# A ternary layer that passes two tiles together over its weights, with the weight sums made in the mamba scans

### What does this kernel compute?

```python
# layer 0, mixer (mamba): D_INNER 2048, 32 heads, state 64, convolution of 4
xn = x * rsqrt(mean(x * x) + EPS) * norm_scale
gate, ssm_in, dt_raw, B, C = split(xn @ w_in)
h = silu(conv_bias + sum(conv_weight[k] * xp[:, k:k + T] for k in range(4)))
dt = softplus(dt_raw + dt_bias)
A_bar = exp(-exp(A_log) * dt)
states = scan(a_r * b_l + b_r) over (A_bar, B * dt * h)
y = einsum(states, C) * silu(gate)
return x + y @ w_out

# layer 0, feed-forward: FF = 4096, weights made ternary by their own mean
def _ternary(w):
    scale = max(mean(abs(w)), 1e-8)
    return clip(round(w / scale), -1, 1)
h = gelu(einsum('bsd,fd->bsf', x, _ternary(W1)) + b1)
out = einsum('bsf,df->bsd', h, _ternary(W2)) + b2

# layer 1: gated linear attention, then a gated feed-forward (not touched)
```

### Which lines change?

In phase B two tiles pass together over the 32 units, twice, in place of four passes of one tile. The units are taken in a new order: up for the first half of the hidden channels (8 units), down from that half (8), then the same for the second half; the down products of a half are added to the activations at once. Both tiles of a pass are normed before it: tiles 0 and 1 ahead of the first unit, tiles 2 and 3 near the end of the first pass. ScalarE and VectorE make units six ahead of TensorE. The casts of phase C's weights are issued in the second pass.

In phase A the pieces get two buffers of their own (other buffers are put over each other in their place), and the sums are made where the scan runs: ten pieces of a tile in its scan, six after its gates.

```diff
-    ws = [V.sb(f"ws{i}", [128, 1024], F32) for i in range(3)]
+    ws = [P.sb(f"ws{i}", [128, 1024], F32) for i in range(2)]
+    cvt = eb
...
+    rms, var = t1
...
+    def load_piece(e, k):
+        if k >= 2:
+            e.wait_ge(S["a_ws"], k - 1)
+        e.dma_start(ws[k % 2][:], G["B_piece"](k)).then_inc(S["d_s%d" % (k % 2)], 16)
+    AFTER_SCAN = {38: 10, 40: 11, 44: 12, 46: 13, 48: 14, 49: 15}
...
-                if i > 0 and u in range(2, 18, 2):
-                    load_piece(e, i - 1, 16 * (i - 1) + 8 + (u - 2) // 2)
-                if u >= 42:
-                    for k in ([16 * i + u - 42] if i + 1 < ntiles else [48 + 2 * (u - 42), 49 + 2 * (u - 42)]):
-                        load_piece(e, i, k)
+                if u in (29, 30):
+                    load_piece(e, 16 * i + u - 29)
+                if u == 32:
+                    for k in range(2, 10):
+                        load_piece(e, 16 * i + k)
+                if u in AFTER_SCAN:
+                    load_piece(e, 16 * i + AFTER_SCAN[u])
...
-                if i > 0 and c % 2 == 1:
-                    sum_piece(e, 16 * (i - 1) + 8 + c // 2)
...
                     state_cast(e, i, m // 8)
+                if m % 3 == 0 and m > 0:
+                    sum_piece(e, 16 * i + m // 3 - 1)
...
-            for k in range(16 * i, 16 * i + (8 if i + 1 < ntiles else 16)):
+            for k in range(16 * i + 10, 16 * i + 16):
                 sum_piece(e, k)
```

The core of phase B, ScalarE, VectorE and TensorE:

```diff
     def act(e):
...
+        for i in range(2):
+            norm_tile(e, i)
...
+        for n in range(LEAD):
+            signs(e, n)
+        for p in range(2):
+            for r in range(32):
+                kind, h, k = place(r)
+                if p == 0 and r + LEAD < 32:
+                    signs(e, r + LEAD)
+                if kind == "up":
+                    for g in range(4 * k, 4 * k + 4):
+                        fc = 16 * h + g // 2
+                        e.wait_ge(S["p_h"], 64 * p + 32 * h + g + 1)
+                        e.activation(hb[:, g * TILE:(g + 1) * TILE], pkm[(96 * p + 48 * h + g) % 6][:, 0:TILE], AF.Gelu,
+                                     bias=sb1[:, fc:fc + 1]).then_inc(S["a_h"], 1)
+                if p == 0 and r == 25:
+                    for i in range(2, 4):
+                        norm_tile(e, i)
...
     def dve(e):
...
+        for i in range(2):
+            norm_dve(e, S, i, xr, L, xn[i], None)
         e.wait_ge(S["d_ini"], 32)
+        for n in range(LEAD):
+            ternary(e, n)
+        for p in range(2):
+            for r in range(32):
+                if r >= 2:
+                    add_down(e, p, r - 2)
+                if p == 0 and r + LEAD < 32:
+                    ternary(e, r + LEAD)
+                if p == 0 and r in (28, 30):
+                    i = r // 2 - 12
+                    norm_dve(e, S, i, xr, L, xn[i % 2], (S["p_h"], 64))
+            add_down(e, p, 30)
+            add_down(e, p, 31)
...
     def pe(e):
...
+        for p in range(2):
+            for r in range(32):
...
+                if kind == "up":
+                    for g in range(4 * k, 4 * k + 4):
+                        b, a = g // 2 % 2, g % 2
+                        if r == 0 and b == 0:
+                            e.wait_ge(S["v_xn"], 16 * (2 * p + a + 1))
+                        bank_free(e, base + g)
+                        for c in range(KC):
+                            op = e.matmul(pkm[(base + g) % 6][:, 0:TILE],
+                                          ring[n % NS][:, b * 1024 + c * 128:b * 1024 + (c + 1) * 128],
+                                          xn[a][:, c * TILE:(c + 1) * TILE], start=(c == 0), stop=(c == KC - 1))
+                        op.then_inc(S["p_h"], 1)
+                else:
+                    for a in range(2):
+                        g = 32 + 2 * k + a
+                        bank_free(e, base + g)
+                        for f in range(16):
...
+                            op = e.matmul(pkm[(base + g) % 6][:, 0:TILE], ring[n % NS][:, f * 128:(f + 1) * 128],
+                                          hb[:, (2 * f + a) * TILE:(2 * f + a + 1) * TILE],
+                                          start=(f == 0), stop=(f == 15))
+                        op.then_inc(S["p_o"], 1)
+                if p == 0 and r in (26, 29):
+                    norm_pe(e, S, 2 + (r - 26) // 3, L)
```

More of the change, by code:

```diff
@@ L87, in phase_A @@
     mean = P.sb("mean", [128, TILE], F32)
-    var = P.sb("var", [128, TILE], F32)
     rstd = P.sb("rstd", [128, TILE], F32)
-    rms = P.sb("rms", [128, TILE], F32)
     ptmp = [P.sb(f"ptmp{i}", [128, TILE], F32) for i in range(2)]
@@ L93, in phase_A @@
     halo = P.sb("halo", [128, 64], BF16)
-    cvt = [P.sb(f"cvt{i}", [128, TILE], F32) for i in range(2)]
+    ws = [P.sb(f"ws{i}", [128, 1024], F32) for i in range(2)]
     hb = P.sb("hb", [128, 16 * TILE], BF16)
@@ L123, in phase_A @@
     epsr = P.sb("epsr", [128, 1], F32)
[L126 to L131, removed]
-    ws = [V.sb(f"ws{i}", [128, 1024], F32) for i in range(3)]
+    X2 = P.sb("X2", [128, DI], BF16)
+    CE = [P.sb(f"CE{i}", [128, TILE], BF16) for i in range(4)]
+    eb = [P.sb(f"eb{i}", [128, TILE], F32) for i in range(2)]
+    cvt = eb
     U = Scope(nc, main, "pAu_")
@@ L160, in phase_A @@
                "p_pj a_pj a_cx v_cv a_cv a_dt v_dt p_ms v_ms a_bt p_gt a_gt p_hT v_X v_X2 p_sU v_st a_sb g_dec "
-               "d_s0 d_s1 d_s2 a_ws p_E a_E v_M p_y a_y g_CE v_yg p_w p_o v_o")
+               "d_s0 d_s1 a_ws p_E a_E v_M p_y a_y g_CE v_yg p_w p_o v_o")
     G["ring"] = [S["d_w%d" % k] for k in range(NS)], 16 * NU * ntiles // NS
[L165 to L172, removed]
+    def load_piece(e, k):
[3 more added lines that the diff above has]
+    AFTER_SCAN = {38: 10, 40: 11, 44: 12, 46: 13, 48: 14, 49: 15}
     def x_tile(i, c):
@@ L263, in sum_piece @@
     def sum_piece(e, k):
-        e.wait_ge(S["d_s%d" % (k % 3)], 16 * (k // 3 + 1))
-        e.activation(ws[k % 3][:], ws[k % 3][:], AF.Abs,
+        e.wait_ge(S["d_s%d" % (k % 2)], 16 * (k // 2 + 1))
+        e.activation(ws[k % 2][:], ws[k % 2][:], AF.Abs,
                      accum_out=G["acc"][:, k:k + 1]).then_inc(S["a_ws"], 1)
@@ L285, in exp_L @@
         n = 16 * i + p
-        if p == 0 and i > 0:
-            e.wait_ge(S["a_ws"], 16 * i)
         e.wait_ge(S["p_E"], 48 * i + nth_eL(p) + 1)
@@ L499, in x_decayed @@
             e.wait_ge(S["p_sU"], n)
-        if n > 0 and q == 0 and hh == 0:
-            e.wait_ge(S["a_ws"], 16 * i)
         ed = msb[:, 128 + q * 32 + 16 * hh:128 + q * 32 + 16 * hh + 16].rearrange("p (j f) -> p j f", f=2)
@@ L621, in pool @@
                 e.wait_ge(S["a_E"], 48 * i + nth_eL(pc) + 1)
-                if pc == 0 and i > 0:
-                    e.wait_ge(S["a_ws"], 16 * i)
                 if m >= 4:
@@ L806, in pe @@
                     op.then_inc(S["p_w" if half == 0 else "p_o"], 1)
-    V.close()
     P.close()
@@ L889, in phase_B @@
     NW = 6
+    LEAD = 6
     P = Scope(nc, main, "pB_")
@@ L898, in phase_B @@
     xn = [P.sb(f"xn{i}", [128, KC * TILE], BF16) for i in range(2)]
-    hb = P.sb("hb", [128, NFC * TILE], BF16)
+    hb = P.sb("hb", [128, 32 * TILE], BF16)
     ring = [P.sb(f"ring{i}", [128, 2048], BF16) for i in range(NS)]
@@ L912, in phase_B, with place, piece, bound @@
     S = P.sems("d_ini d_s0 d_s1 d_s2 d_s3 d_s4 d_s5 d_t0 d_t1 d_t2 d_t3 d_t4 d_t5 d_t6 d_t7 "
-               "v_ini v_sc p_sc a_sg v_tn a_xq p_st a_m2 v_var a_rs v_xn p_h a_h p_w p_o v_o")
+               "v_ini v_sc p_sc a_sg v_tn a_xq p_st a_m2 v_var a_rs v_xn p_h a_h p_o v_o")
     d_w, w0 = G["ring"]
-    piece = G["B_piece"]
-    def unit_used(n):
[L922 to L927, removed]
+    def place(r):
+        return ("up", "down")[r // 8 % 2], r // 16, r % 8
+    def piece(m):
+        kind, h, k = place(m // 2)
+        unit = 8 * h + k if kind == "up" else 16 + 2 * k + h
+        return G["B_piece"](2 * unit + m % 2)
+    def bound(m):
+        w = 0 if place(m // 2)[0] == "up" else 1
+        return thr[:, w:w + 1]
+    def unit_used(n):
+        p, r = divmod(n, 32)
+        kind, h, k = place(r)
+        if kind == "up":
+            return S["p_h"], 64 * p + 32 * h + 4 * k + 4
+        return S["p_o"], 32 * p + 16 * h + 2 * k + 2
     def load_unit(e, n):
         e.wait_ge(*unit_used(n - NS))
-        e.wait_ge(S["d_t%d" % (n % NS)], 16 * min(4, n // NS))
+        e.wait_ge(S["d_t%d" % (n % NS)], 64)
         e.dma_start(ring[n % NS][:], wt[n % 32]).then_inc(d_w[n % NS], 16)
@@ L937, in store_unit, with bank_free @@
         e.dma_start(wt[n], ring[n % NS][:]).then_inc(S["d_t%d" % (n % NS)], 16)
[L939 to L949, removed]
+    def bank_free(e, g):
+        if g >= 6:
+            b, r = divmod(g - 6, 48)
             if r < 32:
-                e.wait_ge(S["a_h"], 32 * i + r + 1)
+                e.wait_ge(S["a_h"], 32 * b + r + 1)
             else:
-                e.wait_ge(S["v_o"], 8 * i + r - 32 + 1)
```

(85 more changed lines are left out.)

### What does the profiler show before the change?

One profiled execution on the slowest core, in us unless ns is written; L12 is line 12 of the kernel. 1 busy time (PEld: TensorE's weight loads), 2 busy tenths in 40 slices (PEclk: granted clock), 3 DMA queues, 4 the chain that ended last, 5 costly groups with the idle time before them and its releaser, 6 DMA issues.

```text
span 2414.2 us, 29654 instructions; the slowest of 8 cores (2395.0 to 2414.2 us)
## 1 busy us (share of the span) xinstructions
PE 1947.3 (81%) x9174; PEld 876.9 (36%) x9354; DVE 986.3 (41%) x1474; ACT 981.9 (41%) x1571; POOL 244.2 (10%) x201
## 2 busy tenths in 40 slices
PE   3457967967877845849999996788888699999999
PEld 1123424424433412314444442233333244444444
DVE  6725576476475423561202004544655223131321
ACT  3526576576565444744141304334333321212110
POOL 5112503404223100000000000000000000000000
PEclk8767987998987877989999998889999899999999
DMA  9970650650451369995577724778000344536354
GB/s 155 134 144 10 201 185 1 189 175 30 138 169 54 91 180 227 315 311 126 180 162 197 191 88 148 100 101 140 1 1 1 105 144 153 196 135 214 118 186 146
DMA packets 105607, 334.39 MB, mean 139 GB/s; under 512 B 12680, under 2 KB 12976, under 8 KB 102320
## 3 DMA queue, kind: packets, MB, share of 16 engines
q1 hardware_dynamic: 96096, 289.80, 38.0%
q0 software_dynamic: 8736, 42.61, 13.9%
q10 hardware_dynamic: 624, 0.06, 0.0%
HBM read 349.61 MB, written 67.63 MB: 173 GB/s over the span
## 4 chain that ended last, share of the span: by engine, by line
PE 56%; DVE 12%; DMA 11%; ACT 10%; issue 8%; POOL 2%; SPq 1%; DVEq 0%; ACTq 0%; POOLq 0%
PE pD_pkm L1614 14%; PE pB_pkm L1074 7%; PE pD_pkm L1628 7%; PE pB_pkm L1059 6%; DMA pB_ws<-B_W 5%; PE pAp_bank L641 4%; PE pC_bank L1423 3%; PE pC_bank L1445 2%; PE pC_bank L1475 2%; DVE pA_cvt L476 2%; DMA A_wt_scr<-A_W 2%; DMA pAy_ws<-B_W 1%; DMA pA_ring<-A_wt_scr 1%; DMA pB_ring<-B_wt_scr 1%; PE pAp_bank L804 1%
## 5 line engine op out<-in xcount | busy, mean ns | idle before, releaser
L641 PE MATMUL pAp_bank<-pA_xn,pA_ring 128*128 128x512 bf16 x1065 | 267.6, 406 | 123.8 <-DMA pA_ring<-A_wt_scr 87.3
L1614 PE MATMUL pD_pkm<-pD_xn,pD_wu 128*128 128x512 bf16 x1506 | 332.1, 380 | 16.1 <-DVE pD_xn L874 14.5
L1059 PE MATMUL pB_pkm<-pB_xn,pB_ring 128*128 128x512 bf16 x1003 | 228.1, 384 | 53.3 <-ACT pB_hb L989 33.8
L1074 PE MATMUL pB_pkm<-pB_hb,pB_ring 128*128 128x512 bf16 x1004 | 225.3, 382 | 41.3 <-DVE xr L1034 28.7
L1614 PEld LDWEIGHTS pD_pkm<-pD_xn,pD_wu 128*128 128x128 bf16 x1536 | 150.6, 98 | 197.6 <-issue 17.6
L641 PEld LDWEIGHTS pAp_bank<-pA_xn,pA_ring 128*128 128x128 bf16 x1088 | 109.1, 103 | 274.1 <-issue 169.0
L1590 DVE TENSOR_TENSOR pD_hb<-pD_gs,pD_pkm 128x512 bf16<-128x512 bf16 x96 | 66.0, 687 | 268.3 <-PE pD_pkm L1614 252.9
L1628 PE MATMUL pD_pkm<-pD_hb,pD_wd 128*128 128x512 bf16 x752 | 165.6, 379 | 0.8
L1059 PEld LDWEIGHTS pB_pkm<-pB_xn,pB_ring 128*128 128x128 bf16 x1024 | 99.5, 99 | 181.2 <-issue 68.6
L1074 PEld LDWEIGHTS pB_pkm<-pB_hb,pB_ring 128*128 128x128 bf16 x1024 | 100.1, 98 | 165.8 <-issue 49.4
L476 DVE SCALAR_TENSOR_TENSOR pA_cvt<-pA_sbm,pA_scw,pA_cvt 128x512 f32<-128x512 bf16 x192 | 145.9, 760 | 29.7 <-ACT pA_cvt L356 11.3
(11 more groups left out here) (192 smaller groups left out, 2661.2 us busy)
## 6 DMA issues: line engine op xcount, KB each, us to landing
pA_ring<-A_wt_scr SPq DMA_DIRECT2D x200, 256.0 KB, 5.4
pB_ring<-B_wt_scr SPq DMA_DIRECT2D x96, 512.0 KB, 4.2
pD_wu<-D_wgu_scr SPq DMA_DIRECT2D x96, 512.0 KB, 4.1
pAy_ws<-B_W SPq DMA_DIRECT2D x64, 512.0 KB, 6.0
pB_ws<-B_W SPq DMA_DIRECT2D x64, 512.0 KB, 11.5
pD_wd<-D_wd_scr SPq DMA_DIRECT2D x32, 768.0 KB, 5.1
B_wt_scr<-pB_ring SPq DMA_DIRECT2D x32, 512.0 KB, 12.3
D_wgu_scr<-D_wgu POOLq DMA_DIRECT2D x4, 3072.0 KB, 32.0
```

The lines of the kernel that those rows point to most:

```text
L641: op = e.matmul(dst[:, 0:TILE], ring[n % NS][:, k * 128:(k + 1) * 128], xn[:, k * TILE:(k + 1) * TILE], start=(k == 0), stop=(k == KC - 1))
L1059: op = e.matmul(pkm[(40 * i + fc) % 6][:, 0:TILE], ring[n % NS][:, (fc % 2) * 1024 + k * 128:(fc % 2) * 1024 + (k + 1) * 128], xn[i % 2][: ...
L1074: op = e.matmul(pkm[(40 * i + 32 + dm) % 6][:, 0:TILE], ring[n % NS][:, f * 128:(f + 1) * 128], hb[:, fc * TILE:(fc + 1) * TILE], start=(f ...
L1614: op = e.matmul(bank(m)[:, 0:TILE], wu[n % NU][:, half * 1024 + k * 128:half * 1024 + (k + 1) * 128], xn[i % 2][:, k * TILE:(k + 1) * TILE ...
```

### How long did it take before?

| what | value |
|---|---|
| time, median of 3 runs | 2421.96 us |
| the profiled execution's own time | 2415.71 us |
| its span (slowest core; cores 2395.0 to 2414.2) | 2414.2 us |
| TensorE matmul busy | 1947.3 us (81%) |
| VectorE / ScalarE / GpSimd busy | 986.3 / 981.9 / 244.2 us |
| mean granted clock of TensorE, by core | 0.901 to 0.908 of full speed |
| HBM read / written | 349.61 / 67.63 MB |
| chain that ended last: TensorE / VectorE / DMA / ScalarE / issue | 56 / 12 / 11 / 10 / 8% |

### What did the forecast say?

The prediction took the ternary layer to be paced by matmuls, with tile 0 waiting for weight making at DMA 0.99 busy. Ternary net -47 us and mamba net -10 us gave about -57 us: 2365 us, range 2338 to 2394.

### Did it help?

New time over old: 0.9744, so faster.

The kernel after takes 2364.61 us (median of 4 runs, 2357.96 to 2365.49), 0.9744 of the kernel before (95% interval 0.9721 to 0.9766), so 2.6% less: 62 us, with 57 to 68 us in the interval. Against the median of three runs before, 2421.96 us, it is 57 us less. The range held it (2338 to 2394, forecast 2365), and the side was right.

A forecast was written before the change was run, and what follows sets the result against it.

The forecast's parts named there:

- a gross gain of 84 us: Ternary layer: passing two tiles together hides tile 0's wait for the making of the weights, 198 us instead of 113.6: -84 us.
- the prediction's own 5.0 us: Ternary layer: a unit's two loads and a store, 1.57 MB, take about 5.0 us at 312 GB/s.
- The second norm ahead of the first product: Start of the ternary layer: both tiles are normed before the first unit, the second norm overlapping only in part: +18 us.
- The stall behind it: Start of the ternary layer: ScalarE makes 14 pieces' signs before its first gelu, six banks hold 1.5 units of products: +14 us.
- The border of the passes: Ternary layer, where the passes meet: VectorE's norm of the last tile stands before the adds that free banks: +5 us.
- The mamba layer: Mamba layer as a whole: tail -17 us, convolutions -3 us, scans +10 us, net -10 us.
- The tail: End of the mamba layer: weight sums pace it; the output's 128 matmuls from 831.8 would be done near 860: -17 us.
- The scans: Mamba layer's scans: 40 sums of 1.16 us more on ScalarE, at about 0.25 us each: +10 us.
- The stretches with the convolutions: Mamba layer's convolutions: they lose eight sums a tile, but VectorE paces them: -3 us.
- The strongest way to the slower side: Scans and ternary layer's start: 40 sums at 1.5 us give +60 us, the start stalls 45 us more: about 2460 us.

### Why was the prediction right?

**The main cause.** In the kernel before, the ternary weights were made while the first of four tiles (tile 0) passed over them, and the traffic for that kept the DMA engines at 0.99: one tile's matmuls could not cover it. Over two tiles a unit's matmuls last longer than its traffic, so TensorE no longer waits: averaged over cores, the ternary layer's products took 534.7 us from first to last before and 466.2 after. Its 2048 product matmuls need 442.0 us (256 in 55.25 us); with the norms' matmuls among them (3 x 3.45 us before, 2 x 3.45 after) 82 us of waits, and of matmuls slowed behind them, were left before and 17 after. With the new ternary layer put alone into the kernel before, the time was 0.9765 of before, about 57 us less, with the same 466.3 us. That the traffic was most of what tile 0 waited for is shown by loading only half of each piece, from the seventh on, in the kernel before: 42.6 us came off the layer's products with all the work of the engines in place.

**The size of it.** The prediction took tile 0's 198 us against 113.6 at the pace of the other tiles, a gross gain of 84 us, and gave 14 us for a stall at the start and 5 us for the border of the passes back inside the layer, which leaves 65; measured 68.5. The total was right, but its reason, the traffic of the units, covers only a part of it: 32 units at the prediction's own 5.0 us are 161 us, 48 us above the 113.6. Two things that it did not name were in the 84 us as well.

**A cast in the same stretch.** The change also moves a cast of one of phase C's weights out of the stretch in which the ternary weights are made. In the kernel before, a piece's load took 32.29 us to land beside that cast (from 924.51 us). Taking only the cast out of the kernel before gave 17 us less (14.3 in the layer's products), and putting it back in the kernel after cost 11.4 us there. So about a fifth of the gain comes from that line and not from the passes over two tiles.

**VectorE's order at the end of tile 0.** In the kernel before, VectorE makes all 64 pieces, then norms tile 1, and only then adds tile 0's down products, while TensorE has six banks and stands once they are full. From the slowest core (start us, us, engine, instruction, in brackets the idle time before it and what ended it):

```profile
1072.48 2.48 DVE L1024 SCALAR_TENSOR_TENSOR pB_ring<-pB_ws,pB_thr,pB_wsg 128x1024 bf16<-128x1024 f32 x2 [1.27 <-ACT pB_wsg L944]
...
1074.87 0.68 DVE L864 TENSOR_TENSOR pB_var<-pB_stat,pB_m 128x512 f32<-128x512 f32 x1
...
1088.95 3.38 DVE L1034 SCALAR_TENSOR_TENSOR xr<-pB_pkm,pB_sb,xr 128x512 f32<-128x512 f32 x5
...
1089.95 2.29 PE L1074 MATMUL pB_pkm<-pB_hb,pB_ring 128*128 128x512 bf16 x5 [28.71 <-DVE xr L1034]
```

TensorE stood for 28.7 us until the first add. In the first half of that the last units were still being made; the 15.0 us behind the last compare, the same on all eight cores, are the norm's. In the kernel after, the adds of a half follow its products at once, and the last norms run under matmuls. No run changes this order alone, so the 15 us are read from the trace and not shown by an experiment; nor does any run take the longer lead (six units made ahead) or the new order of the units by itself. By an estimate from these figures, 48 us of unit traffic, 14 of the cast and 15 of the norm are 77 of the 84 us.

**The second norm ahead of the first product.** Forecast 18 us, measured 17.6 (31.9 to 49.5 us from the mamba layer's last matmul to the first product).

**The stall behind it.** Forecast 14 us, from signs for 14 pieces ahead of the first gelu, with room for 1.5 units of products in the banks. On the slowest core 48 matmuls run from 928.4 us in 12.1 us, and then TensorE stands for 14.2 us until the first gelu has freed a bank. The place and the size were right, but the signs are not the whole cause: the 14 signs take 16 us of the 38 from the first of them to the first gelu, and ScalarE waits 9.1 us of that time for VectorE and 12.6 us for loads to land.

**The border of the passes.** Forecast 5 us, measured 0.15: VectorE's last norm runs from 1161.0 to 1174.0 us, and TensorE has matmuls of the last units until 1174.58 and goes on at 1174.72. The norm fits under them by half a microsecond, so this is close to luck.

**The mamba layer.** Forecast -10 us; with its change alone the kernel took 0.9948 of before, 8 to 17 us less. All three of its terms were mis-sized, and the errors partly cancel. The tail: forecast -17 us, measured 62.5 to 48.4, -14 (and -15 to -18 beside the other kernels with the old form). The scans: forecast +10 us for 40 sums at 0.25 us each, measured 254.7 to 270.1, +15.4, so 0.39 us each. The stretches with the convolutions: forecast -3, measured 390.9 to 384.2, -6.7. Net it is -5.4 us between these two traces and 5 to 10 us beside the others. With the sums cut to 32 columns, loads in place, the scans went back to 253.2 us: ScalarE's 1.06 us a sum is what costs, and of it about 0.4 us shows.

In all: -50.9 us in the ternary layer by the traces (-68.5 + 17.6) and -5.4 in the mamba layer, so -56.3 beside 57 forecast; the ratio of the whole kernels gives 62 (57 to 68). That the sum of the stages comes so close is in part luck: the 84 us were read off tile 0 as a whole, whatever was in it, and the misses of the other terms offset one another. The strongest way to the slower side, in which each sum delays its scan by 1.5 us and the layer's start stalls 45 us more, did not come about: it was 0.39 us, and the start stalled as forecast. What stays open is why the convolutions' stretches gained twice what I gave them; no run takes their sums alone away.

### What carries over to other kernels?

Where weights are made on the fly, compare for one unit the time of its DMA traffic with the time of the matmuls that use it: here 5.0 us against 3.5 for one tile and 7.1 for two. With two tiles the layer ran at 7.3 us a unit, the time of its matmuls; with one tile it ran at 6.2 us a unit and not at 5.0, and what was left over pointed at other causes, a cast and a norm in the way, that the comparison does not see. Before all of a slow stretch is put down to one cause, work out what that cause alone would take. A one-time transfer that needs no particular moment (a cast for a later phase) belongs in the stretch where the DMA engines have room, and not where the making of weights still waits for its loads. Work put on an engine inside a tight loop of three engines is not free even where that engine is idle for a third of the time: 1.06 us of ScalarE cost 0.39 us here. The mamba layer still gained: the tail and the stretches between the scans, which the sums left, got 21 us shorter and the scans 15 us longer.

### What did the runs show of the hardware?

- A cast from DRAM to DRAM of one weight (4.2 MB read, 2.1 MB written) filled the DMA engines while moving little, and held up the loads of another queue. In the kernel after with the first cast put back into the first pass (stretch and its length in us; busy us of TensorE's matmuls, weight loads, VectorE, ScalarE, GpSimd; granted clock, DMA share, GB/s):

```profile
980.00:1000.00 20.00, 11.29 (x51) 4.83 (x49) 2.48 (x2) 4.63 (x7) 0.00 (x0) 0.88 1.00 202
```

  The engines are 1.00 busy at 202 GB/s, against 303 GB/s at 0.98 in the kernel after without it (960 to 980 us), and a load of 524 KB needed 31.64 us where the median is 6.5 us in the kernel after. The Trainium skill, "DMA: Bandwidth & Descriptors", section "Queues, rings and completion order", says that each DMA engine takes turns between the queues that have work, a packet at a time. That the load was slowed and not stopped agrees with it, but no run here shows the order of the packets.
- TensorE's granted clock in the kernel after was 0.66 of full speed in the stretch from 940 to 960 us, where it was busy 5.77 of 20 us, and 1.00 in the next, where it had no gap. It was 1.00 in the stretches read from there on, in both passes and over the border between them. In the kernel before it was 0.50 from 1075 to 1090 us, where TensorE was busy 0.05 of 15 us.
- A sum of absolute values over 32 columns still held ScalarE for 0.22 to 0.23 us and over 1024 columns for 1.06 us, so most of a full sum is paid by the column.
